# Attention scores over half-height key blocks, product-key scores and up product in other forms, and later semaphore clearing in a whole four-layer kernel

## The diff under test

- Attention: the block form of the keys has four head slots instead of eight, with a mask that is the sum of the two halves of the old one. The scores of 8 heads come from products over 64 of the 128 rows at a time, 256 columns each instead of 512; heads come out in another order, which the product with the values follows.
- Product-key scores: the keys lie as they are (two halves of 64 rows) instead of in a block-diagonal tile of 256 columns; each half is a product over 64 rows and 128 columns.
- Up product: `wg` and the turned rows are split into a high and a low part of type float32r, and three products (high-high, high-low, low-high) take the place of one fp32 product. The split of `wg` is made once, in a part of the sums table; the split of the rows is one more VectorE instruction per tile.
- The turned weights table `cwT` has five parts of 8 blocks by 128 rows instead of two whole tables of 16 blocks by 256 rows.
- Two VectorE operations (the weighing product and the comparison `past`) become `scalar_tensor_tensor`.
- The semaphores of a stage are cleared by GpSimd inside the next stage, instead of in a block between them (all stages).

```diff
+        self.stale = []
+
+    def clear_stale(self, pool):
+
+        for sems, ctx in self.stale:
+            for s in sems:
+                pool.sem_clear(s)
+
+    def release_stale(self):
+        for sems, ctx in self.stale:
+            ctx.close()
+        self.stale = []
 
 
 class Stage:
...
     def close(self):
-        with self.nc.Block() as block:
-            @block.gpsimd
-            def _(pool):
-                for s in self.sems:
-                    pool.sem_clear(s)
+
+        self.core.stale.append((self.sems, self.sem_ctx))
...
-    wg, wd = sb("wg", [P, C, E]), sb("wd", [P, NB, D])
-    wq, bdk = sb("wq", [P, C, NH * P]), sb("bdk", [P, NH, 256])
-    hTf, hT = sb("hTf", [P, C, PU]), [sb(f"hT{i}", [P, C, PU]) for i in range(2)]
+    wg, wd = [sb(n, [P, C, E], FP32R) for n in ("wg_hi", "wg_lo")], sb("wd", [P, NB, D])
+    PARTS = ((0, 0), (0, 1), (1, 0))
...
-    cwT = sb("cwT", [P, 2, NB, PU])
+    cwT = sb("cwT", [P, 5, NB // 2, P])
...
-        nc.vector.tensor_copy(hT[par][:], hTf[:]).then_inc(hT_ready, 1)
+        nc.vector.tensor_copy(hT[par][0][:], hTf[:]).then_inc(hT_hi_made, 1)
+        dve.wait_ge(hT_hi_made, t + 1)
+        nc.vector.scalar_tensor_tensor(out=hT[par][1][:], in0=hTf[:], scalar=1.0, in1=hT[par][0][:],
+                                       op0=ALU.mult, op1=ALU.subtract).then_inc(hT_ready, 1)
...
     def scores_pe(pe, t, par, g):
-        for n in range(2):
-            u = S0 + 2 * g + n
-            pe.wait_ge(in_emptied, t * NIN + Q0 + 2)
-            in_free(pe, t, u)
-            for k in range(2):
-                h = 2 * n + k
-                i = nc.tensor.matmul(in_bank(par, u)[:, k * 256:(k + 1) * 256], qT[:, h, g * P:(g + 1) * P], bdk[:, h, :],
+        u = S0 + 2 * g
+        pe.wait_ge(in_emptied, t * NIN + u)
+        pe.sem_inc(passed, 1)
+        for h in range(NH):
+            for s in range(2):
+                half = slice(64 * s, 64 * s + 64)
+                i = nc.tensor.matmul(in_bank(par, u + s)[:, h * P:(h + 1) * P], qT[half, h, g * P:(g + 1) * P], keys[half, h, :],
                                      start=True, stop=True)
-            i.then_inc(in_filled, 1)
+                if h == NH - 1:
+                    i.then_inc(in_filled, 1)
 
     def scores_act(act, t, par, g):
         if some((t - 1) * 2 * PG + 2 * g + 2):
             act.wait_ge(sum_pool, (t - 1) * 2 * PG + 2 * g + 2)
...
-        nc.vector.tensor_scalar(past[:], i1[:], float(NB), None, ALU.is_ge)
+        nc.vector.scalar_tensor_tensor(out=past[:], in0=i1[:], scalar=float(NB), in1=fixed[:].unsqueeze(1).broadcast_to([P, NH, TOP]),
+                                       op0=ALU.is_ge, op1=ALU.mult)
...
+    def part_of(par, g, half):
+        return 3 + half if g else (1 + par if half else 0)
...
-        if g == 0 and n == 0 and some((t - 1) * SLOTS):
-            act.wait_ge(hh_ready, (t - 1) * SLOTS)
-        nc.scalar.activation(cwT[:, par, 4 * n:4 * n + 4, g * P:(g + 1) * P], TB[n % 2][:].rearrange("p (b t) -> p b t", t=P),
+        used = (t - 1) * SLOTS + 2 * n + 2 if g == 1 or n < 2 else (t - 1) * SLOTS
+        if some(used) and (not isinstance(t, int) or t > 0):
+            act.wait_ge(hh_ready, used)
+        nc.scalar.activation(cwT[:, part_of(par, g, n // 2), n % 2 * 4:n % 2 * 4 + 4, :], TB[n % 2][:].rearrange("p (b t) -> p b t", t=P),
...
+        G = GB[p % 2][:].rearrange("p (g b t) -> p g b t", g=PG, t=P)
         for n in range(2):
             blk = 2 * p + n
-            for c in range(C):
-                i = nc.tensor.matmul(GB[p % 2][:, n * PU:(n + 1) * PU], wg[:, c, blk * P:(blk + 1) * P], hT[par][:, c, :],
-                                     start=(c == 0), stop=(c == C - 1))
+            for m, (pw, ph) in enumerate(PARTS):
+                for c in range(C):
+                    i = nc.tensor.matmul(G[:, :, n, :], wg[pw][:, c, blk * P:(blk + 1) * P], hT[par][ph][:, c, :],
+                                         start=(m == 0 and c == 0), stop=(m == len(PARTS) - 1 and c == C - 1))
         i.then_inc(g_ready, 1)
...
-        nc.vector.tensor_tensor(out=hh[:, p % 2, :], in0=a[:, p % 2, :],
-                                in1=cwT[:, par, 2 * p:2 * p + 2, :].rearrange("p b t -> p (b t)"), op=ALU.mult).then_inc(hh_ready, 1)
+        first = part_of(par, 0, p // 4)
+        nc.vector.scalar_tensor_tensor(out=hh[:, p % 2, :].rearrange("p (g k) -> p g k", g=PG), in0=a[:, p % 2, :].rearrange("p (g k) -> p g k", g=PG),
+                                       scalar=1.0, in1=cwT[:, first:3 + p // 4 + 1:3 + p // 4 - first, 2 * p % 8:2 * p % 8 + 2, :].rearrange("p g b t -> p g (b t)"),
+                                       op0=ALU.mult, op1=ALU.mult).then_inc(hh_ready, 1)
...
+    def split_act(act, c):
+        act.wait_ge(tables_in, 16 * C)
+        nc.scalar.activation(wg[0][:, c, :], raw_wg[c], ACT.Copy).then_inc(wg_hi_made, 1)
+
+    def split_pool(pool, c):
+        pool.wait_ge(wg_hi_made, c + 1)
+        nc.gpsimd.tensor_tensor(out=wg[1][:, c, :], in0=raw_wg[c], in1=wg[0][:, c, :], op=ALU.subtract).then_inc(wg_lo_made, 1)
+
...
-    km = [sb(f"km{i}", [P, C, BU, H8, S]) for i in range(2)]
+    H4 = H8 // 2
+    hmask4, hmask4_made = sb("hmask4", [P, H4]), sem("hmask4_made")
+    km = [sb(f"km{i}", [P, C, BU, H4, S]) for i in range(2)]
...
+    def pair_of(s):
+        r, c, h = s // 4, s // 2 % 2, s % 2
+        return c * 4 + r * 2 + h
...
-            for h in range(half * H8 // 2, (half + 1) * H8 // 2):
+            for h in range(half * H4 // 2, (half + 1) * H4 // 2):
                 i = nc.scalar.activation(km[par][:, c, :, h, :], kT[:, c, :].rearrange("p (b k) -> p b k", k=S), ACT.Copy,
-                                         scale=hmask[:, h:h + 1])
+                                         scale=hmask4[:, h:h + 1])
             if half:
...
-                                    in0=kT[:, c, :].rearrange("p (b k) -> p b k", k=S).unsqueeze(2).broadcast_to([P, BU, H8, S]),
-                                    in1=hmask[:].unsqueeze(1).unsqueeze(3).broadcast_to([P, BU, H8, S]),
+                                    in0=kT[:, c, :].rearrange("p (b k) -> p b k", k=S).unsqueeze(2).broadcast_to([P, BU, H4, S]),
+                                    in1=hmask4[:].unsqueeze(1).unsqueeze(3).broadcast_to([P, BU, H4, S]),
...
+        if g == 0 or not quant:
+            pe.sem_inc(passed, 1)
         for c in range(C):
-            for b in range(2):
-                i = nc.tensor.matmul(SB[g][c][64 * b:64 * b + 64, :], qT[par][:, c, (2 * g + b) * S:(2 * g + b + 1) * S],
-                                     km[par][:, c, 2 * g + b, :, :].rearrange("p h k -> p (h k)"), start=not quant, stop=(not quant or b == 1),
-                                     skip_group_check=True)
+            for r, b in ((0, 0), (1, 1), (0, 1), (1, 0)):
+                rows = slice(64 * r, 64 * r + 64)
+                i = nc.tensor.matmul(SB[g][r][64 * b:64 * b + 64, c * H4 * S:(c + 1) * H4 * S],
+                                     qT[par][rows, c, (2 * g + b) * S:(2 * g + b + 1) * S],
+                                     km[par][rows, c, 2 * g + b, :, :].rearrange("p h k -> p (h k)"), start=not quant,
+                                     stop=(not quant or c == C - 1), skip_group_check=True)
...
-        for p in range(NH // 2):
+        for s in range(NH // 2):
+            p = pair_of(s)
             for b in range(2):
-                i = nc.tensor.matmul(OB[g][64 * b:64 * b + 64, p * 2 * HV:(p + 1) * 2 * HV], pT[:, p, 64 * b:64 * b + 64],
+                i = nc.tensor.matmul(OB[g][64 * b:64 * b + 64, p * 2 * HV:(p + 1) * 2 * HV], pT[:, s, 64 * b:64 * b + 64],
                                      vbd[par][:, 2 * g + b, p, :, :].rearrange("p j d -> p (j d)"), start=True, stop=True)
```

More of the change, by code:

```diff
@@ L72, in __init__ @@
         self.core, self.nc, self.name = core, core.nc, name
-        self.ctx, self.sems = ExitStack(), []
+        self.ctx, self.sem_ctx, self.sems = ExitStack(), ExitStack(), []
     def sb(self, name, shape, dt=FP32):
@@ L83, in sem @@
     def sem(self, name):
-        s = self.ctx.enter_context(self.nc.semaphore(f"{self.name}_{name}"))
+        s = self.sem_ctx.enter_context(self.nc.semaphore(f"{self.name}_{name}"))
         self.sems.append(s)
@@ L127, in _ @@
         def _(pool):
+            core.clear_stale(pool)
             nc.gpsimd.memset(core.neghalf[:], -0.5).then_inc(zeroed, 1)
@@ L134, in _ @@
             nc.gpsimd.tensor_copy(core.identb[:], core.ident[:]).then_inc(made, 1)
+    core.release_stale()
     st.close()
@@ L1080, in peer_stage @@
     NTAB = NB // 4
-    wg, wd = sb("wg", [P, C, E]), sb("wd", [P, NB, D])
-    wq, bdk = sb("wq", [P, C, NH * P]), sb("bdk", [P, NH, 256])
-    hTf, hT = sb("hTf", [P, C, PU]), [sb(f"hT{i}", [P, C, PU]) for i in range(2)]
+    wg, wd = [sb(n, [P, C, E], FP32R) for n in ("wg_hi", "wg_lo")], sb("wd", [P, NB, D])
+    PARTS = ((0, 0), (0, 1), (1, 0))
```

(90 more changed lines are left out.)

## What the kernel has to compute

```python
# both attentions, per head of 16 values:
attn = softmax(einsum('blhd,bmhd->bhlm', q, k) * scale + mask)
out = einsum('bhlm,bmhd->blhd', attn, v).reshape(B, L, C) @ wo.T
...
# sizes of the product-key part:
B, T, D = (2, 128, 256)
H, K, DK = (4, 8, 64)
E = 2048
NK = 128
...
x = x + _L0_ffn_ref(_layernorm(x, axis=-1), L0_ffn_Wq, L0_ffn_keys, L0_ffn_e_down, L0_ffn_e_up)
```

## Where the time went without the edit

| what | value |
|---|---|
| time, median of 3 (lowest, highest) | 4469.21 us (4468.95, 4474.68) |
| the profiled execution: its time, its span | 4470.75 us, 4469.0 us |
| busy over the span: PE, VectorE, ScalarE, GpSimd | 88%, 60%, 45%, 20% |
| mean granted TensorE clock | 0.937 of full speed |
| first up product of `peer` starts, last starts | 423.2 us, 1192.5 us |
| first attention scores start | 34.1 us; the last ones of the last attention 4092.1 us |
| VectorE form of the spread keys (128x2048) | 48 times, median 2284 ns |
| ScalarE form of the spread keys (128x256) | 128 times, median 621 ns |
| `peer` stage, 840 to 900 us: PE, VectorE, ScalarE, GpSimd busy | 60.00, 53.89, 35.60, 21.94 us of 60 |
| weight load of an up product in `peer` (L1322), median | 190 ns |
| last attention, 3900 to 3960 us: PE, VectorE, ScalarE busy | 51.79, 43.50, 41.08 us of 60 |

### Its profile

The page is one execution under the profiler, slowest core; times in us unless marked ns, Lnnn a source line. Parts: engine busy times, 40 slices in busy tenths (PEclk is TensorE's granted clock), DMA queues, the critical chain, the costliest instruction groups (busy, mean ns, idle before and its releaser), DMA issues. The chain is left out here.

```text
span 4469.0 us, 75168 instructions
## 1 busy us (share of the span) xinstructions
PE 3938.7 (88%) x25479; PEld 3286.7 (74%) x25480; DVE 2667.5 (60%) x6005; ACT 2026.6 (45%) x5275; POOL 901.0 (20%) x742
## 2 busy tenths in 40 slices
PE   6885999999999886999999999699989997887791
PEld 4554899999776774788888888588878886665771
DVE  6886998998577227555555555444443334776633
ACT  6885666666322433444434443333333334665140
POOL 1112323233100432000000000122223331000245
PEclk9997999999998996999999999899999998998695
DMA  2001000000001005111111111422232221001244
GB/s 69 15 15 45 1 1 1 0 0 1 22 21 50 1 6 177 46 41 38 40 39 35 39 39 39 111 70 69 69 99 73 75 70 36 15 12 41 92 135 130
DMA packets 149039, 209.51 MB, mean 47 GB/s; under 512 B 20593, under 2 KB 87953, under 8 KB 148369
## 3 DMA queue, kind: packets, MB, share of 16 engines
q1 hardware_dynamic: 141888, 187.14, 13.7%
q0 software_dynamic: 6864, 18.75, 1.5%
HBM read 178.18 MB, written 27.66 MB: 46 GB/s over the span
## 5 line engine op out<-in xcount | busy, mean ns | idle before, releaser
L1227 ACT ACTIVATE peer_tab<-peer_sims 128x128 f32<-128x128 f32 x1024 | 305.7, 393 | 0.0
L1234 POOL TENSOR_TENSOR peer_tab<-peer_sims 128x2048 f32<-128x2048 f32 x64 | 246.3, 3868 | 289.2 <-ACT peer_sims L1211 260.0
L1282 DVE SCALAR_TENSOR_TENSOR peer_tab<-peer_tab,peer_th 128x2048 f32<-128x2048 f32 x128 | 298.3, 2373 | 2.6 <-ACT peer_tab L1227 2.3
L1299 PE MATMUL bank<-ident,peer_tab 128*128 128x128 f32 x2048 | 247.8, 275 | 24.6 <-DVE peer_tab L1282 24.6
L1299 PEld LDWEIGHTS bank<-ident,peer_tab 128*128 128x128 f32 x2048 | 234.5, 142 | 37.9 <-DVE peer_tab L1282 25.4
L1349 PE MATMUL bank<-peer_wd,peer_hh 128*128 128x256 f32 x1024 | 242.0, 379 | 1.3 <-DVE peer_hh L1340 1.3
L1322 PE MATMUL bank<-peer_hT,peer_wg 128*128 128x256 f32 x1024 | 242.7, 380 | 0.0
L640 DVE TENSOR_TENSOR moe2a_b<-moe2a_a,moe2a_spread 128x512 f32<-128x512 f32 x104 | 78.7, 757 | 236.2 <-ACT moe2a_a L614 233.2
L1322 PEld LDWEIGHTS bank<-peer_hT,peer_wg 128*128 128x128 f32 x1024 | 195.1, 191 | 26.6
L640 DVE TENSOR_TENSOR moe2b_b<-moe2b_a,moe2b_spread 128x512 f32<-128x512 f32 x96 | 68.0, 708 | 233.3 <-ACT moe2b_a L614 232.9
L1349 PEld LDWEIGHTS bank<-peer_wd,peer_hh 128*128 128x128 f32 x1024 | 188.2, 190 | 24.2 <-DVE peer_hh L1340 1.9
(11 more groups left out here) (503 smaller groups left out, 11191.6 us busy)
## 6 DMA issues: line engine op xcount, KB each, us to landing
mha_wo<-mha_wo SPq DMA_DIRECT2D x128, 256.0 KB, 2.7
moe2b_spread<-moe_shares SPq DMA_DIRECT2D x48, 256.0 KB, 3.1
moe2a_spread<-moe_shares SPq DMA_DIRECT2D x40, 256.0 KB, 3.3
m_y_rows<-moe_y SPq DMA_DIRECT2D x79, 128.0 KB, 1.7
att_ctxT<-in_ctxT_dram SPq DMA_DIRECT2D x32, 256.0 KB, 2.7
lin_ctxT<-in_ctxT_dram SPq DMA_DIRECT2D x16, 256.0 KB, 2.7
mem_ctxT<-in_ctxT_dram SPq DMA_DIRECT2D x16, 256.0 KB, 2.8
mem_ctx<-in_ctx_dram SPq DMA_DIRECT2D x16, 256.0 KB, 3.2
```

Source lines behind the costliest of these rows:

```text
L1227: i = nc.scalar.activation(tab[g][h][:, b * P:(b + 1) * P], sims[:, g, h, P:2 * P], ACT.Identity, bias=sims[:, g, h, b:b + 1])
L1234: nc.gpsimd.tensor_tensor(out=tab[g][h][:].rearrange("p (a b) -> p a b", b=P), in0=sims[:, g, h, P:2 * P].unsqueeze(1).broadcast_to([P, NB ...
L1282: nc.vector.scalar_tensor_tensor(out=tab[g][h][:], in0=tab[g][h][:], scalar=th[:, g, h:h + 1], in1=tab[g][h][:], op0=ALU.is_ge, op1=ALU.mu ...
L1299: i = nc.tensor.matmul(TB[n % 2][:, j * P:(j + 1) * P], tab[g][h][:, blk * P:(blk + 1) * P], core.ident[:], start=(j == 0 and h == 0), sto ...
```

## Forecast, written ahead of the run

TensorE was taken to bound the product-key stage, no single engine the first attention. Savings of 58 (product-key stage), 22 and 30 (attentions) and 16 (seams) sum to 126 us, giving 4343 us, range 4300 to 4395.

## On the chip

The kernel now needs 1.7% less time.

The changed kernel took 4398.36 us (4394.85 to 4400.86, 4 runs) beside 4471.94 us before: ratio 0.9834, 95% interval 0.9817 to 0.9851. It is 74 us faster, where 126 us had been forecast.

A forecast was written before the change was run, and what follows sets the result against it.

The forecast's parts named there:

- 58 us: Product-key stage: shorter up product and scores on TensorE save 3.6 us in each of 16 tiles, about 58 us.
- The step that failed: Product-key stage: VectorE gets one operation more and two expected to be cheaper, so stays just below TensorE; no size given.
- The forecast tile: Product-key stage: a tile of about 48 us was to lose 3.6 us.
- TensorE's terms: Product-key stage, per tile: up product 13.8 to 11.5 us, saving 2.3; scores with overlapping halves save 1.3 more.
- The feared case: Product-key stage: products bound by 0.19 us weight loads, no overlap; stage loses 70 us, total 4500 us; chance of slower 0.05.
- The attentions: First attention: 1.4 us per unit, 16 units, 22 us; last: 1.9 us each, 30 us; from spread and scores.
- The later clearing of semaphores: Seams between stages, where VectorE idled 2.36 us: some dozen at 1.3 us give 16 us.

## Looking back

### Why the prediction was wrong, and where it was right

- **The main cause.** Of the 126 us forecast, 58 us were to come from the product-key stage, and that stage went from 831.5 to 830.5 us. TensorE was its bound before (in a stretch of 600 us inside the stage it was busy for 600.00) and its own work became 3.4 us shorter a tile, but VectorE was so near behind that it became the bound: 559 us of 600 busy against 540, with TensorE down to 572. With the stage put back whole and the rest left changed, the kernel took 4403.74 us in place of 4398.36, intervals overlapping; with GpSimd's sums cut to an eighth and VectorE's instructions left alone, TensorE filled 600.00 us of 600 again, the stage fell by 48 us and the kernel took 4362.74 us; with a quarter of VectorE's masks cut short the stage fell by 37 us. TensorE stayed close behind: with only its up product put back to fp32 the stage grew by 11 us, a third of the 37 us of work that this adds by the forecast.

- **The step that failed** is the sentence that VectorE "gets one operation more and two that I expect to be cheaper, so it should stay just below TensorE". Neither of the two, the weighing product of the experts and the comparison `past`, became cheaper: in the stretch 480 to 1080 us the weighing product had a mean of 1013 ns before and 1024 after, the comparison `past` 1761 and 1903. Their length is not their work: with GpSimd's sums cut short they take 733 and 192 ns. Both forms of each are held up while GpSimd runs a 3.8 us sum, and where they are not held up the new forms are no shorter either (0.19 us in place of 0.18, and 0.68 us in both), so another form of the instruction gave nothing back. The split of the turned rows added 0.69 us, up to 3.98 us when it was held up too. VectorE's busy time per tile, its share of the stretch times the tile, went from 43.3 us (540 of 600, 48.1 us) to 44.4 us (559 of 600, 47.7 us). Only some 37.6 us of it are work, an estimate from the run with short sums (505 of 600, 44.7 us).

- **How full is full.** The forecast tile was 48.1 less 3.6, or 44.5 us; VectorE's 44.4 us of busy time would have filled all of it but 0.1 us. VectorE takes its list in order and in each tile still waited some 1.7 us for TensorE to free a buffer, so here it was the bound at 93% busy, before it was busy all the time.

- **The start of the stage** was not counted at all. Before, the first up product came 53.6 us after the stage's start, now 60.4 us: VectorE's normalization of the next rows took 9.00 us while GpSimd made the low part of the up weights (8.99 us). With the stage put back whole that time was 53 us again. These 7 us ate the 6 us that the 16 tiles did give.

- **TensorE's terms were right.** Six one-pass products in place of two fp32 ones and scores over half the rows were to save 3.6 us a tile; with GpSimd's sums cut short, where VectorE lets TensorE run, a tile is 3.4 us shorter. The feared case, one-pass products that start no faster than their 0.19 us weight loads and half-row products that do not overlap, did not come: the first start every 0.12 us, and the second overlap. (The time given for that case was rounded down: 4469 and 70 less 30 are 4509 us, not 4500.) The Trainium skill, page "TensorEngine Tiling (Array Packing)", section "Key Properties", states that different tiles of the array can run weight loads and matmuls in parallel; 16 score instructions in 1.16 us agree.

- **The attentions** were to give 22 and 30 us and, seams at their ends included, gave 31.9 and 25.7. The time between two units fell by 1.8 us in the first (297.4 to 270.0 us for 15 units), forecast 1.4, and by 1.3 us in the last (327.1 to 306.8 us for 15.5 units), forecast 1.9. At the seams behind them VectorE's idle time fell by 2.6 and 2.9 us, which belongs to the clearing of semaphores. That leaves 29.3 and 22.8 us: the sum is the 52 us of the forecast, but by luck, as the first gave 7 us more and the last 7 us less. What in a unit gave how much was only argued.

- **The later clearing of semaphores** was to give 16 us, from a dozen seams at 1.3 us. Six stages with no other change became 12.5 us shorter, the seams at their ends included. With the three other seams, behind the two attentions and behind the product-key stage (VectorE's idle time there fell by 2.6, 2.9 and 2.1 us), that makes some 20 us, an estimate, from nine seams: fewer than counted and worth more each. The product-key stage without its seam is then about 1 us longer than before.

### What to carry to other kernels

Before shortening the work of the engine that is busy all the time, look at the next one: here it was busy for 90% of the time, and it became the bound once the first engine's tile was 1% shorter. Split its busy time into work and blocking, by the shortest and the mean duration of one instruction: where they differed (191 and 1903 ns here), another form of that instruction was worth nothing, while cutting the neighbour engine's long instructions short made the stage 48 us shorter. And compare stage by stage from the start of each: the total said "1.7% faster", the stages said "one of them gave nothing".

### What the runs showed that I had not expected

- A VectorE instruction on 32 values per row took 3.48 us while GpSimd ran a sum of 3.8 us and 0.19 us without. Over a tile the blocking cost VectorE some 6.8 us of 44.4, an estimate (44.4 less the 37.6 us of the run with GpSimd's sums cut short).
- The blocking is the same for the old and the new form of `past`. The old one, a comparison of one input with a constant, took 3.47 us in the 17 of 32 cases that met one of GpSimd's sums and 0.18 us in the others; the new one, with two inputs, 3.48 us in 16 of 32 and 0.19 us in the others. The medians (3470 and 1838 ns) differ by that one case alone, and a gain must not be read from them.
- Scores in four quarters of the array overlap. Groups of the last attention of the changed kernel, 3780 to 3960 us:

```profile
L2584 PE MATMUL bank<-att_km,att_qT 64*64 64x256 f32 x288 | 19.7, 389 | 0.0
```

That is 18 sets of 16 instructions, 1.09 us a set. In the kernel before, with two halves by columns only, 17 sets of 8 instructions of twice the width took 32.9 us there, 1.94 us a set:

```profile
L2518 PE MATMUL bank<-att_km,att_qT 128*64 128x512 f32 x136 | 32.9, 605 | 0.0
```
